# Loading the first eight expert tiles by wait values worked out on the chip

## The chip, the cores and the metric

One core of one Trainium2 chip. The metric is the device time of one execution in microseconds, as the median of repeated runs.

## The reference

The input is 32 graphs of 256 nodes with 128 features, 8192 tokens in all. A graph attention layer runs first, on the layer norm of `x`: projection by `W`, scores from the two halves of `a`, a leaky slope of 0.2, `adj == 0` masked, softmax, weighted sum, and the result is added to `x`. Then comes a mixture of experts on the layer norm of the sum:

```python
gate_logits = xf @ Wg + bg                 # [8192, 8]
top_w, top_i = jax.lax.top_k(gate_logits, TOP_K)   # TOP_K = 2
top_w = jax.nn.softmax(top_w, axis=-1)
for e in range(E):                          # 8 experts, D 128, H 512
    h = jax.nn.gelu(xf @ W1[e] + b1[e], approximate=False)
    out = out + w_dense[:, e:e + 1] * (h @ W2[e] + b2[e])
x = x + out
```

The kernel computes each expert only for the tokens that chose it: 16384 pairs of a token and an expert.

## The kernel before, in words

**Attention and routing.** Tokens are worked in `NB` = 8 batches of four graphs (1024 tokens, `BT` = 8 blocks of 128). For each batch the attention, the second layer norm and the gate are computed; VectorE finds the two chosen experts of each token, TensorE ranks the choices with triangular and all-ones matmuls (`rank`, L630 to L640), and every choice gets a row number in a DRAM table, `expert_rows`, in which each expert has a region of its own. `picks_before` is the number of choices of each expert in all batches so far.

**Scatter.** GpSimd writes the normalised rows into the table, 16 indirect DMAs a batch of 128 rows each (L369). They count on one semaphore for the even and one for the odd batches, `s_scat[0]` and `s_scat[1]`; each reaches 16 * 8 * 8 = 1024 when all of its four batches have landed.

**The tile table.** After the last batch the counts of the experts are read from PSUM (`COUNT`, the matmul at L691, the copy at L1038). VectorE rounds them up to tiles of 256 rows, takes the running sum over experts, and builds by a chain of small linked operations (L1040 to L1059; `lt` makes each wait for the one before) the table of up to 71 tiles: first row (`row_of`) and expert (`expert_of`) of each, and the row at which each expert's region ends (`fill_row`). The last of them raises `s_tab`.

**The SyncE queue at this point** (L304 to L324). SyncE waits for `s_tab`. For each expert it reads the end of the region from SBUF into a register (L305) and writes 256 rows of filler behind it by a DMA from the SBUF tile `filler` (L306), so that the open end of the last tile holds rows that go nowhere. A filled spare region behind all experts, rows from `E * RS` on, was written from the same tile at the start of the kernel (L293). Then SyncE waits for all fills (`s_filled`) and for all scatters of both parities (L311), reads 16 rows of the table into registers (L324), and issues for each tile `s` a transposing load of its rows into `xT` (L316, eight buffers, `XS`), and a load of its tags (L320), the row numbers to which its results go.

**Experts.** In the meantime ScalarE and VectorE split the weights into a high and a low fp16 half (L466, L469, L1071); TensorE waits for all of that (`s_wlo`, L696), reads the expert numbers into registers (L265), and waits for the load of tile 0. For each tile TensorE multiplies by `W1` (`hidden`, L707 to L709), ScalarE applies gelu (L544), VectorE splits the result (L1076, L1078), TensorE multiplies by `W2` three tiles later (`output`, L723 to L725), VectorE adds the bias (L1087), and GpSimd scatters the tile's 256 results to DRAM in two indirect DMAs (L381). When all have landed the two results of each token are loaded and added to `X` (L1107).

Of the kernel before, what the change touches and what calls it, by code (L numbers as in the profile page):

```python
# [19 lines left out]
I32 = mybir.dt.int32  # L20
U32 = mybir.dt.uint32
ALU = mybir.AluOpType
ACT = mybir.ActivationFunctionType
AX = mybir.AxisListType.X
RMAX = bass.bass_isa.ReduceOp.max

P = 128
# [8 lines left out]
def graph_moe(nc, x, adj, W, a, Wg, bg, W1, b1, W2, b2, out):  # L36
    B, N, D = x.shape
    E, _, H = W1.shape
    TOK = B * N
    TT = TOK // P  # L40
    GT = N // P
    G = 4
    BT = G * GT
    Q = G // 2
    NB = B // G
    C = H // P
    T = 256
    TH = T // P
    NT = (2 * TOK + E * (T - 1)) // T
    XS = 8  # L50
# [3 lines left out]
    TAB = NT + -NT % XS  # L54
    SPARE = NT - 2 * TOK // T
    RS = TOK + T
# [10 lines left out]
    rows_d = nc.dram_tensor("expert_rows", [E * RS + SPARE * T, ROW], F32).ap()  # L67
# [4 lines left out]
    with ExitStack() as ctx:  # L72
        def sb(name, shape, dt=F32):
            return ctx.enter_context(nc.sbuf_tensor(name, shape, dt))

        def sem(name):
            return ctx.enter_context(nc.semaphore(name))
# [7 lines left out]
        ones16 = sb("ones16", [P, P], BF16)  # L85
# [3 lines left out]
        region = sb("region", [P, BT, E])  # L89
        y_row = sb("y_row", [P, 2, TT], U32)  # L90
        tau = sb("tau", [P, TAB])
        filler = sb("filler", [P, SPARE * TH, ROW])
# [53 lines left out]
        picks_before16 = sb("picks_before16", [P, E], BF16)  # L146
# [7 lines left out]
        gap = sb("gap", [P, TT])  # L154
        wts = sb("wts", [P, 2, TT])

        cnt = sb("cnt", [P, E])
        cnt_i = sb("cnt_i", [P, E], I32)
        tiles = sb("tiles", [P, E])
        cum = sb("cum", [P, 4, E])  # L160
        done = sb("done", [P, TAB, E])
        donec = sb("donec", [P, TAB, E])
# [5 lines left out]
        fill_row = sb("fill_row", [P, E], I32)  # L168
# [14 lines left out]
        s_filled = sem("s_filled")  # L183
# [38 lines left out]
        s_scat = [sem("s_scat_even"), sem("s_scat_odd")]  # L222
        s_egap = sem("s_egap")
        s_cnt = sem("s_cnt")
        s_tab = sem("s_tab")
# [17 lines left out]
        s_sturn = sem("s_sturn")  # L243
# [11 lines left out]
        MISC = bank[7]  # L255
        LOGITS = MISC[:, 64:64 + BT * E]
        RANK = MISC[:, 128:128 + BT * E]
        COUNT = MISC[:, 192:192 + E]

        Z = [[bank[1], bank[2]], [bank[3], bank[4]]]  # L260
        Y = [bank[5], bank[6], bank[7], bank[0]]
# [9 lines left out]
        @block.sync  # L271
        def _(sp):

            def load_x(b):
                sp.dma_start(X[:, bass.ds(b * BT, BT), :], x_v[:, bass.ds(b * BT, BT), :]).then_inc(s_x, 16)

            def load_adj(b):
                sp.dma_start(adj_sb[:, :, :], adj_v[:, bass.ds(b * BT, BT), :]).then_inc(s_adj, 16)

            load_x(0)  # L280
            for dst, src in ((w_in[:, :], W), (wg[:, :], Wg),
                             (b1_in[0:E * C, :], b1.rearrange("e (c p) -> (e c) p", p=P))):
                sp.dma_start(dst, src).then_inc(s_wl, 16)
            load_adj(0)
            sp.wait_ge(s_x, 16)
            load_x(1)
            sp.dma_start(w1f[:, :].rearrange("p (e h) -> p e h", e=E), W1.rearrange("e d h -> d e h")
                         ).then_inc(s_w1, 16)
            sp.dma_start(w2f[:, :].rearrange("p (k d) -> p k d", d=D), W2.rearrange("e (c p) d -> p (e c) d", p=P)
                         ).then_inc(s_w2, 16)  # L290

            sp.wait_ge(s_const, 2)
            sp.dma_start(rows_d[E * RS:E * RS + SPARE * T, :].rearrange("(h p) r -> p h r", p=P),  # L293
                         filler[:, :, :]).then_inc(s_filled, 16)
            for b in range(1, NB - 1):
                sp.wait_ge(s_x, b * 16 + 16)
                load_x(b + 1)
                sp.wait_ge(s_mask, b * G)
                load_adj(b)
            sp.wait_ge(s_mask, (NB - 1) * G)  # L300
            load_adj(NB - 1)

            sp.wait_ge(s_tab, 1)
            for e in range(E):  # L304
                row = sp.value_load(fill_row[0:1, e:e + 1], min_val=0, max_val=E * RS)  # L305
                sp.dma_start(rows_d[bass.ds(row, T), :].rearrange("(h p) r -> p h r", p=P),  # L306
                             filler[:, 0:TH, :]).then_inc(s_filled, 16)
            sp.wait_ge(s_filled, 16 * (E + 1))

            for parity in range(2):  # L310
                sp.wait_ge(s_scat[parity], 16 * BT * NB)  # L311

            def load(s, row):
                if s >= XS:
                    sp.wait_ge(s_z, 2 * (s - XS) + 2)
                sp.dma_start_transpose(xT[:, s % XS, :].rearrange("p (c n) -> p c n", c=2),  # L316
                                       parts_d[bass.ds(row, T), 0:2 * D]).then_inc(s_load[s % XS], 16)
                if s >= TS:
                    sp.wait_ge(s_ysc[s % YR], 16 * TH * ((s - TS) // YR + 1))
                sp.dma_start(tag[:, s % TS, :, :], rows_d[bass.ds(row, T), D:ROW].rearrange("(h p) r -> p h r", p=P),  # L320
                             allow_slow_non_contiguous=True).then_inc(s_tag[s % TS], 16)

            for s0 in range(0, NT, ES):
                rows = nc.values_load_multi_w_load_instructions(  # L324
                    row_of[0:1, s0:min(s0 + ES, NT)], [sp.engine], min_val=0, max_val=E * RS + SPARE * T - T,
                    skip_runtime_bounds_check_because="every row of the tile table is the first of T rows")[1]
                for s in range(s0, min(s0 + ES, NT)):
                    load(s, rows[s - s0])

            for k in range(YR):  # L330
                sp.wait_ge(s_ysc[k], 16 * TH * len(range(k, NT, YR)))

            def load_y(q, k):
                for c in range(2):
                    sp.dma_start(yf[:, k, c, :, :], y_v[:, c, bass.ds(q * FT, FT), :]).then_inc(s_yl[k], 16)

            for k in range(YS):
                load_y(k, k)
            with sp.Fori(1, FC // YS) as r:
                for k in range(YS):  # L340
                    sp.wait_ge(s_fin, r * YS + (k + 1 - YS))
                    load_y(r * YS + k, k)
# [218 lines left out]
        def _(pe):  # L561
# [68 lines left out]
            def rank(j):  # L630


                pe.wait_ge(s_picks, j + 1)
                flat = picks[:, :, :].rearrange("p t e -> p (t e)")
                pe.matmul(RANK[:, :], before16[:, :], flat, start=True, stop=False)
                for t in range(1, BT):
                    pe.matmul(RANK[:, t * E:], ones16[:, :], flat[:, 0:(BT - t) * E], start=False, stop=False)
                pe.matmul(RANK[:, :].rearrange("p (t e) -> p t e", e=E), ones16[:, :],
                          picks_before16[:, :].rearrange("p (o e) -> p o e", o=1).broadcast_to([P, BT, E]),
                          start=False, stop=True).then_inc(s_rank, 1)  # L640
# [47 lines left out]
            pe.transpose(T_BANK[0:4, 0:P], wmax[:, :], ident[:, :]).then_inc(s_wmaxT, 1)  # L688
            rank(NB - 1)
            pe.wait_ge(s_pack, NB)  # L690
            pe.matmul(COUNT, ones16[:, :], picks_before16[:, :], start=True, stop=True).then_inc(s_cnt, 1)  # L691
            pe.wait_ge(s_wdiag, 1)
            pe.matmul(T_BANK[:, 256:260], ones[0:4, :], wdiag[:, :], start=True, stop=True).then_inc(s_gmax, 1)

# [44 lines left out]
        def _(dve):  # L739
            count = [0]  # L740

            def link(ins, sem_, base=0):

                count[0] += 1
                ins.then_inc(sem_, 1)
                dve.wait_ge(sem_, base + count[0])
# [165 lines left out]
            def lt(ins):  # L912
                link(ins, s_vt)
# [121 lines left out]
            lt(dve.tensor_reduce(wmax_col[:, :], T_BANK[0:4, 0:P], AX, ALU.max))  # L1035
            dve.tensor_scalar(wdiag[:, :], ident[0:4, 0:4], wmax_col[:, :], None, ALU.mult).then_inc(s_wdiag, 1)
            dve.wait_ge(s_cnt, 1)
            lt(dve.tensor_copy(cnt[:, :], COUNT))  # L1038
            scales()
            lt(dve.tensor_scalar(cnt_i[:, :], cnt[:, :], float(T - 1), None, ALU.add))  # L1040
            lt(dve.tensor_scalar(cnt_i[:, :], cnt_i[:, :], T.bit_length() - 1, None, ALU.arith_shift_right))
            lt(dve.tensor_copy(tiles[:, :], cnt_i[:, :]))
            lt(dve.tensor_copy(cum[:, 0, :], tiles[:, :]))
            for n, d in enumerate((1, 2, 4)):
                dve.tensor_copy(cum[:, n + 1, 0:d], cum[:, n, 0:d])
                lt(dve.tensor_tensor(cum[:, n + 1, d:E], cum[:, n, d:E], cum[:, n, 0:E - d], ALU.add))

            lt(dve.tensor_tensor(done[:, :, :], cum[:, 3, :].rearrange("p (o e) -> p o e", o=1).broadcast_to([P, TAB, E]),
                                 tau[:, :].rearrange("p (n o) -> p n o", o=1).broadcast_to([P, TAB, E]), ALU.is_le))
            lt(dve.tensor_reduce(tab_e[:, :], done[:, :, :], AX, ALU.add))  # L1050
            lt(dve.tensor_tensor(donec[:, :, :], done[:, :, :],
                                 tiles[:, :].rearrange("p (o e) -> p o e", o=1).broadcast_to([P, TAB, E]), ALU.mult))
            lt(dve.tensor_reduce(tab_k[:, :], donec[:, :, :], AX, ALU.add))
            lt(dve.tensor_tensor(tab_k[:, :], tau[:, :], tab_k[:, :], ALU.subtract))
            lt(dve.tensor_scalar(tab_k[:, :], tab_k[:, :], float(T), None, ALU.mult))
            lt(dve.scalar_tensor_tensor(tab_row[:, :], tab_e[:, :], float(RS), tab_k[:, :], ALU.mult, ALU.add))
            dve.tensor_copy(row_of[:, :], tab_row[:, :])
            dve.tensor_scalar(expert_of[:, :], tab_e[:, :], float(E - 1), None, ALU.min)
            dve.tensor_tensor(fill_row[:, :], cnt[:, :], region[:, 0, :], ALU.add).then_inc(s_tab, 1)  # L1059

            dve.wait_ge(s_egap, 1)
            lt(dve.tensor_scalar(wts[:, 1, :], gap[:, :], 1.0, None, ALU.add))
# [75 lines left out]
```

## Time and profile before

| | us |
|---|---|
| median of 3 runs | 528.44 (527.4 to 528.91) |
| the profiled execution | 530.93 |
| its span in the trace | 529.1 |
| mean granted TensorE clock | 0.814 |
| busy: DVE, PE, ACT, POOL | 433.6, 334.2, 313.0, 300.3 |

Times in the trace are counted from the span's start. The span is what the engines' records cover; the execution's own time is 1.8 us longer. The order of the kernel shows in the slices of the page: the attention and routing up to about 240 us, a gap of the TensorE from there to 270 us in which the last rows are scattered and the weights split, the experts up to about 484 us, the final sum behind them.

### The profile page before, as it was taken

What the parts mean: (1) busy time and instruction counts of PE and PEld (TensorE: products, weight loads), DVE (VectorE), ACT (ScalarE), POOL (GpSimd) and SP (SyncE); (2) the same over time, 40 slices, a digit from 0 to 9 for tenths busy, and PEclk for the clock granted to TensorE, in tenths of its full rate; (3) what the DMA queues carried; (4) which work ended last, traced back from release to release, by engine and by line L of the source; (5) the groups of instructions that cost most, each with busy time, mean ns of one, the idle gap of its engine ahead of it and who ended that gap; (6) DMA issues with size and microseconds to landing.
All of it is one profiled execution on the core that took longest, in us unless ns stands there. A gap on an engine that the chain in (4) does not pass through costs nothing.

```text
span 529.1 us, 12304 instructions
## 1 busy us (share of the span) xinstructions
PE 334.2 (63%) x3468; PEld 306.5 (58%) x3468; DVE 433.6 (82%) x1323; ACT 313.0 (59%) x713; POOL 300.3 (57%) x285
## 2 busy tenths in 40 slices
PE   1627749394949466240059999999999999910000
PEld 1526638293938455240049999999999999810000
DVE  5647998999998979998629999998999999900997
ACT  3547878787787848017937767767777777600000
POOL 2000017676777777776705777777777777774000
PEclk9858787977778797655569999999999999975555
DMA  8974041524414111111434655444444442112996
GB/s 258 328 166 121 0 126 42 159 73 133 126 43 132 37 55 40 52 50 51 125 56 87 106 103 112 105 94 92 96 92 95 94 96 67 48 46 80 333 345 195
DMA packets 115313, 58.98 MB, mean 111 GB/s; under 512 B 63995, under 2 KB 108960, under 8 KB 115252
## 3 DMA queue, kind: packets, MB, share of 16 engines
q1 hardware_dynamic: 97872, 36.63, 28.8%
q0 software_dynamic: 8640, 16.87, 10.3%
q10 hardware_dynamic: 8740, 4.72, 3.0%
q8 instruction: 32, 0.52, 0.4%
q14 instruction: 29, 0.24, 0.2%
HBM read 25.85 MB, written 23.94 MB: 94 GB/s over the span
## 4 chain that ended last, share of the span: by engine, by line
POOL 33%; issue 20%; PE 17%; DVE 14%; ACT 5%; DMA 2%; DVEq 1%; POOLq 1%; SPq 0%; ACTq 0%
POOL expert_out L381 23%; POOL expert_rows L369 9%; PE bank L610 5%; DVE X L1107 4%; PE bank L601 4%; ACT S L423 3%; PE bank L585 2%; PE bank L592 2%; PE bank L626 2%; DVE S L819 2%; PE bank L619 1%; ACT S L430 1%; DVEq L1107 1%; POOLq L381 1%; DVE stats L777 1%
## 5 line engine op out<-in xcount | busy, mean ns | idle before, releaser
L381 POOL DMA_INDIRECT expert_out<-y_sb,tag x142 | 157.9, 1112 | 60.6 <-issue 43.0
L544 ACT ACTIVATE S<-bank,b1T,inv 128x256 f32<-128x256 f32 x284 | 137.2, 563 | 60.2 <-PE bank L709 60.0
L369 POOL DMA_INDIRECT expert_rows<-pack_even,target_even x64 | 69.4, 1084 | 94.7 <-DVE target_even L906 76.1
L723 PE MATMUL bank<-w2h,adj_sb 128*128 x568 | 100.2, 219 | 1.2 <-DVE hl L1078 1.1
L725 PE MATMUL bank<-w2h,hl 128*128 x568 | 99.8, 219 | 0.0
L724 PE MATMUL bank<-w2l,adj_sb 128*128 x568 | 99.8, 219 | 0.0
L707 PE MATMUL bank<-xT,w1h 128*128 128x256 f16 x284 | 78.4, 276 | 29.8 <-DMA xT<-expert_rows 29.8
L1078 DVE SCALAR_TENSOR_TENSOR hl<-S,scale,adj_sb 128x1024 f16<-128x1024 f32 x71 | 91.2, 1284 | 2.5
L369 POOL DMA_INDIRECT expert_rows<-pack_odd,target_odd x64 | 69.4, 1084 | 26.8 <-issue 20.2
L708 PE MATMUL bank<-xT,w1h 128*128 128x256 f16 x284 | 78.3, 276 | 0.0
L709 PE MATMUL bank<-xT,w1l 128*128 128x256 f16 x284 | 78.3, 276 | 0.0
L1076 DVE TENSOR_SCALAR adj_sb<-S,scale 128x1024 f16<-128x1024 f32 x71 | 61.3, 864 | 18.9 <-ACT S L544 16.4
L601 PE MATMUL bank<-ident,S 128*128 128x128 f32 x128 | 27.9, 369 | 61.2 <-ACT S L430 61.2
L601 PEld LDWEIGHTS bank<-ident,S 128*128 128x128 f32 x128 | 20.5, 190 | 65.6 <-ACT S L430 65.6
L723 PEld LDWEIGHTS bank<-w2h,adj_sb 128*128 128x128 f16 x568 | 55.5, 98 | 3.7 <-issue 2.6
L724 PEld LDWEIGHTS bank<-w2l,adj_sb 128*128 128x128 f16 x568 | 55.5, 98 | 1.3
L1107 DVE SCALAR_TENSOR_TENSOR X<-wf,wts,X 128x128 f32 x128 | 35.4, 347 | 25.3 <-DMA wf<-expert_out 22.7
L725 PEld LDWEIGHTS bank<-w2h,hl 128*128 128x128 f16 x568 | 55.5, 98 | 0.0
L610 PE MATMUL bank<-h_sb,pT 128*128 128x128 f32 x256 | 46.8, 351 | 2.6 <-DVE X L841 2.0
L707 PEld LDWEIGHTS bank<-xT,w1h 128*128 x284 | 28.1, 99 | 32.7 <-issue 29.9
L610 PEld LDWEIGHTS bank<-h_sb,pT 128*128 128x128 f32 x256 | 43.5, 261 | 3.9 <-DVE X L841 2.0
L430 ACT ACTIVATE S<-S,negm 128x256 f32<-128x256 f32 x64 | 31.6, 496 | 7.0 <-DVE S L835 7.0
(153 smaller groups left out, 660.4 us busy)
## 6 DMA issues: line engine op xcount, KB each, us to landing
adj_sb<-in_adj_dram SPq DMA_DIRECT2D x8, 1024.0 KB, 6.0
wf<-expert_out SPq DMA_DIRECT2D x32, 256.0 KB, 6.0
X<-in_x_dram SPq DMA_DIRECT2D x8, 512.0 KB, 7.9
out_dram<-X ACTq DMA_DIRECT2D x16, 256.0 KB, 5.4
expert_out<-y_sb,tag POOLq DMA_INDIRECT x142, 2.6
wf<-in_L_ffn_W_dram SPq DMA_DIRECT2D x1, 2048.0 KB, 13.5
xT<-expert_rows SPq DMA_TRANSPOSE x71
tag<-expert_rows SPq DMA_DIRECT2D x71, 1.0 KB
```

What stands on the lines that cost most here:

```text
L369: pool.indirect_dma_start(rows_d[:, :], bass.IndirectOffsetOnAxis(ap=targets[b % 2][:, c, t:t + 1], axis=0), packs[b % 2][:, c, t, :], Non ...
L381: pool.indirect_dma_start(y_d[:, :], bass.IndirectOffsetOnAxis(ap=tag[:, s % TS, half, :].bitcast(U32), axis=0), y_sb[:, s % YR, half * P: ...
L544: ins = act.activation(hid[:, k, c * T:(c + 1) * T], Z[k][c // 2][:, (c % 2) * T:(c % 2 + 1) * T], ACT.Gelu, bias=b1T[:, bass.ds(e * C + c ...
L601: last = pe.transpose(PT[g % 2][:, n * N + t * P:n * N + (t + 1) * P], S[:, g * GT + t, n * P:(n + 1) * P], ident[:, :])
L610: last = pe.matmul(AR[g % 2][:, t * P:(t + 1) * P], pT[:, g, n * N + t * P:n * N + (t + 1) * P], h_sb[:, g, n, 0:D], start=(n == 0), stop= ...
L707: pe.matmul(z, hi, xT[:, s % XS, 0:T], start=True, stop=False)
L708: pe.matmul(z, hi, xT[:, s % XS, T:2 * T], start=False, stop=False)
L709: last = pe.matmul(z, lo, xT[:, s % XS, 0:T], start=False, stop=True)
L723: pe.matmul(y, hh[:, u % 4, at], hi, start=(c == 0), stop=False)
L724: pe.matmul(y, hh[:, u % 4, at], lo, start=False, stop=False)
L725: last = pe.matmul(y, hl[:, u % 4, at], hi, start=False, stop=(c == C - 1))
L1078: dve.scalar_tensor_tensor(hl[:, k, :], hid[:, s % 2, :], scale[:, 2:3], hh[:, k, :], ALU.mult, ALU.subtract).then_inc(s_split, 1)
```

## The change

TensorE also counts the choices of all batches but the last (`COUNTS[:, 1, :]`, one more matmul in the last `rank`). VectorE shifts both counts, rounding the one of all batches up to tiles and the other down to full tiles. From the running sum it works out for each of the first eight tiles whether all 256 rows come from the batches before the last, and from that a value `landed`: 1024 - 256 = 768 where they do, 1024 where they don't. SyncE waits as before for the even batches (the last even batch is the one before the last), reads the eight values into registers (with their own bounds), and waits before each of the first eight loads for the odd semaphore to reach that tile's value; each wait is followed by an increment of `s_sturn`. Tile 8 waits for 1024. The fills of the open ends are copied from the spare region of the DRAM table, as 16 pieces of 16 rows, instead of from SBUF as 256 rows.

```diff
@@ graph_moe, names
-        cnt = sb("cnt", [P, E])
-        cnt_i = sb("cnt_i", [P, E], I32)
-        tiles = sb("tiles", [P, E])
+        cnts = sb("cnts", [P, 2, E])
+        cnt = cnts[:, 0, :]
+        cnt_i = sb("cnt_i", [P, 2, E], I32)
+        both_tiles = sb("both_tiles", [P, 2, E])
+        tiles, full = both_tiles[:, 0, :], both_tiles[:, 1, :]
+        span = sb("span", [P, 2, E])
+        reached = sb("reached", [P, 2, XS, E])
+        whole = sb("whole", [P, XS])
+        landed = sb("landed", [P, XS], I32)
@@ SyncE
+            sp.wait_ge(s_filled, 16)
             sp.wait_ge(s_tab, 1)
             for e in range(E):
                 row = sp.value_load(fill_row[0:1, e:e + 1], min_val=0, max_val=E * RS)
-                sp.dma_start(rows_d[bass.ds(row, T), :].rearrange("(h p) r -> p h r", p=P),
-                             filler[:, 0:TH, :]).then_inc(s_filled, 16)
+                sp.dma_start(rows_d[bass.ds(row, T), :].rearrange("(a t) r -> a (t r)", a=16),
+                             rows_d[E * RS:E * RS + T, :].rearrange("(a t) r -> a (t r)", a=16)).then_inc(s_filled, 16)
             sp.wait_ge(s_filled, 16 * (E + 1))
 
-            for parity in range(2):
-                sp.wait_ge(s_scat[parity], 16 * BT * NB)
+            sp.wait_ge(s_scat[0], 16 * BT * NB)
+            needed = [sp.value_load(landed[0:1, s:s + 1], min_val=16 * BT * (NB - 2), max_val=16 * BT * NB)
+                      for s in range(XS)]
...
                 for s in range(s0, min(s0 + ES, NT)):
+                    if s < XS:
+                        sp.wait_ge(s_scat[1], needed[s])
+                        sp.sem_inc(s_sturn, 1)
+                    elif s == XS:
+                        sp.wait_ge(s_scat[1], 16 * BT * NB)
                     load(s, rows[s - s0])
@@ TensorE, rank
+                if j == NB - 1:
+                    pe.matmul(COUNTS[:, 1, :], ones16[:, :], picks_before16[:, :], start=True, stop=True)
@@ VectorE, tile table
-            lt(dve.tensor_copy(cnt[:, :], COUNT))
+            lt(dve.tensor_copy(cnts[:, :, :], COUNTS))
             scales()
-            lt(dve.tensor_scalar(cnt_i[:, :], cnt[:, :], float(T - 1), None, ALU.add))
-            lt(dve.tensor_scalar(cnt_i[:, :], cnt_i[:, :], T.bit_length() - 1, None, ALU.arith_shift_right))
-            lt(dve.tensor_copy(tiles[:, :], cnt_i[:, :]))
+            dve.tensor_scalar(cnt_i[:, 0, :], cnt, float(T - 1), None, ALU.add)
+            lt(dve.tensor_copy(cnt_i[:, 1, :], cnts[:, 1, :]))
+            lt(dve.tensor_scalar(cnt_i[:, :, :], cnt_i[:, :, :], T.bit_length() - 1, None, ALU.arith_shift_right))
+            lt(dve.tensor_copy(both_tiles[:, :, :], cnt_i[:, :, :]))
...
+            lt(dve.tensor_tensor(span[:, 0, :], cum[:, 3, :], tiles, ALU.subtract))
+            lt(dve.tensor_tensor(span[:, 1, :], span[:, 0, :], full, ALU.add))
+            lt(dve.tensor_tensor(reached[:, :, :, :],
+                                 span[:, :, :].rearrange("p n (o e) -> p n o e", o=1).broadcast_to([P, 2, XS, E]),
+                                 tau[:, 0:XS].rearrange("p (m n o) -> p m n o", m=1, o=1).broadcast_to([P, 2, XS, E]),
+                                 ALU.is_le))
+            lt(dve.tensor_tensor(reached[:, 0, :, :], reached[:, 0, :, :], reached[:, 1, :, :], ALU.subtract))
+            lt(dve.tensor_reduce(whole[:, :], reached[:, 0, :, :], AX, ALU.add))
+            dve.tensor_scalar(landed[:, :], whole[:, :], float(-2 * 16 * BT), float(16 * BT * NB), ALU.mult, ALU.add)
```

## Rows read from the trace of the kernel before

**Rows 1.** The page: its head and the line of busy times.
```profile
span 529.1 us, 12304 instructions
...
PE 334.2 (63%) x3468; PEld 306.5 (58%) x3468; DVE 433.6 (82%) x1323; ACT 313.0 (59%) x713; POOL 300.3 (57%) x285
```

**Rows 2.** Waits from 262 to 300 us: engine, line, releaser, total us, times, longest.
```profile
PE bank L707 <- DMA xT<-expert_rows: 29.8, 1, 29.8
POOL expert_out L381 <- DVE y_sb L1087: 17.7, 1, 17.7
```

**Rows 3.** Chain of waits, 262 to 285 us: start us, us, what.
```profile
263.70 2.30 DMA expert_rows<-pack_odd,target_odd
266.02 0.03 SPq L311
...
266.10 1.00 SPq L324
267.10 0.45 issue
...
267.65 2.65 DMA xT<-expert_rows
...
270.43 0.39 PE bank L707
...
282.32 1.56 POOL expert_out L381
```

**Rows 4.** Waits from 280 to 485 us, columns as in rows 2.
```profile
POOL expert_out L381 <- issue: 43.0, 141, 0.3
```

**Rows 5.** Stages: window, length, busy (x), PEclk, DMA share, GB/s.
```profile
249.00:262.00 13.00, 0.00 (x0) 0.00 (x0) 9.80 (x17) 12.98 (x23) 9.95 (x11) 0.50 0.48 133
...
270.40:274.20 3.80, 3.77 (x18) 2.70 (x19) 0.00 (x0) 1.84 (x4) 0.00 (x0) 0.50 0.40 70
```

**Rows 6.** SyncE's instructions at L305, L306 and L311: min/median/max ns, first and last start.
```profile
L305 SPq TENSOR_LOAD <-fill_row x8: 264/275/471, 248.3 to 256.6; - x8
...
L306 SPq FUSED_REGOPS  x8: 37/37/48, 249.1 to 257.2; - x8
...
L306 SPq DMA_DIRECT2D expert_rows<-filler x8: 372/372/412, 249.3 to 257.3; - x8
...
DMA to landing us min/median/max: 2.9/3.4/4.1
```

**Rows 7.** TensorE's register load of expert numbers, same columns.
```profile
L265 PEldq TENSOR_LOAD <-expert_of x5: 1083/1115/1292, 262.7 to 438.8; - x5
```

**Rows 8.** VectorE in order of time, 214 to 248 us: start, us, what, shapes.
```profile
214.38 0.23 DVE L860 TENSOR_TENSOR tmp<-tmp,ramp 128x64 f32<-128x64 f32 x1
214.63 0.22 DVE L861 TENSOR_REDUCE f<-tmp 128x8 f32<-128x64 f32 x1
...
242.53 0.17 DVE L1042 CAST tiles<-cnt_i 128x8 f32<-128x8 int32 x1
242.74 0.17 DVE L1043 COPY cum<-tiles 128x8 f32<-128x8 f32 x1
...
243.47 0.29 DVE L1045 COPY cum<-cum 128x4 f32<-128x4 f32 x1
243.55 0.21 DVE L1046 TENSOR_TENSOR cum<-cum 128x4 f32<-128x4 f32 x1
243.80 0.76 DVE L1048 TENSOR_TENSOR done<-cum,tau 128x576 f32<-128x576 f32 x1
244.59 0.75 DVE L1050 TENSOR_REDUCE tab_e<-done 128x72 f32<-128x576 f32 x1
```

**Rows 9.** TensorE ranking the last batch, same columns.
```profile
236.26 0.39 PE L637 MATMUL bank<-picks,ones 128*128 128x56 bf16 x7
```

**Rows 10.** SyncE's DMA issues from 267 us on, same columns.
```profile
267.65 1.33 SPq L316 DMA_TRANSPOSE xT<-expert_rows  x1
...
269.79 1.20 SPq L316 DMA_TRANSPOSE xT<-expert_rows  x1
...
271.73 1.19 SPq L316 DMA_TRANSPOSE xT<-expert_rows  x1
```

**Rows 11.** The page's DMA issues: what, engine, times, KB each, us to landing.
```profile
wf<-expert_out SPq DMA_DIRECT2D x32, 256.0 KB, 6.0
```

More of the change, by code:

```diff
@@ L257, in graph_moe @@
         RANK = MISC[:, 128:128 + BT * E]
-        COUNT = MISC[:, 192:192 + E]
+        COUNTS = MISC[:, 192:192 + 2 * E].rearrange("p (n e) -> p n e", n=2)
         Z = [[bank[1], bank[2]], [bank[3], bank[4]]]
@@ L690, in _ @@
             pe.wait_ge(s_pack, NB)
-            pe.matmul(COUNT, ones16[:, :], picks_before16[:, :], start=True, stop=True).then_inc(s_cnt, 1)
+            pe.matmul(COUNTS[:, 0, :], ones16[:, :], picks_before16[:, :], start=True, stop=True).then_inc(s_cnt, 1)
             pe.wait_ge(s_wdiag, 1)
@@ L1037, in _ @@
             dve.wait_ge(s_cnt, 1)
-            lt(dve.tensor_copy(cnt[:, :], COUNT))
+            lt(dve.tensor_copy(cnts[:, :, :], COUNTS))
             scales()
-            lt(dve.tensor_scalar(cnt_i[:, :], cnt[:, :], float(T - 1), None, ALU.add))
-            lt(dve.tensor_scalar(cnt_i[:, :], cnt_i[:, :], T.bit_length() - 1, None, ALU.arith_shift_right))
-            lt(dve.tensor_copy(tiles[:, :], cnt_i[:, :]))
-            lt(dve.tensor_copy(cum[:, 0, :], tiles[:, :]))
+            dve.tensor_scalar(cnt_i[:, 0, :], cnt, float(T - 1), None, ALU.add)
+            lt(dve.tensor_copy(cnt_i[:, 1, :], cnts[:, 1, :]))
+            lt(dve.tensor_scalar(cnt_i[:, :, :], cnt_i[:, :, :], T.bit_length() - 1, None, ALU.arith_shift_right))
+            lt(dve.tensor_copy(both_tiles[:, :, :], cnt_i[:, :, :]))
+            lt(dve.tensor_copy(cum[:, 0, :], tiles))
             for n, d in enumerate((1, 2, 4)):
@@ L1051, in _ @@
             lt(dve.tensor_tensor(donec[:, :, :], done[:, :, :],
-                                 tiles[:, :].rearrange("p (o e) -> p o e", o=1).broadcast_to([P, TAB, E]), ALU.mult))
+                                 tiles.rearrange("p (o e) -> p o e", o=1).broadcast_to([P, TAB, E]), ALU.mult))
             lt(dve.tensor_reduce(tab_k[:, :], donec[:, :, :], AX, ALU.add))
@@ L1058, in _ @@
             dve.tensor_scalar(expert_of[:, :], tab_e[:, :], float(E - 1), None, ALU.min)
-            dve.tensor_tensor(fill_row[:, :], cnt[:, :], region[:, 0, :], ALU.add).then_inc(s_tab, 1)
+            dve.tensor_tensor(fill_row[:, :], cnt, region[:, 0, :], ALU.add).then_inc(s_tab, 1)
             dve.wait_ge(s_egap, 1)
```

## The prediction, made before the changed kernel was run

> **What bounds the kernel now.** I read the stages first, then the waits of the stretch that the change touches, then its chain, then the queue of SyncE instruction by instruction. By busy time VectorE leads with 433.6 us of 529.1 [rows 1], but that is a sum over stages and says little here. The reader is to see two rows of waits [rows 2]: TensorE stands still for 29.8 us and is released by the load of the first tile, and GpSimd stands still for 17.7 us until VectorE hands it the first result. From then on GpSimd's 142 result scatters follow one another with the short issue gap of 0.3 us and nothing else between them (43.0 us in 141 gaps [rows 4]; no other wait of L381 lies behind its start). So the expert stage is a row of GpSimd instructions whose start is set by the load of tile 0: whatever moves that load moves the end of the kernel by the same amount, as long as the steps between (first matmul 270.43, first result scatter 282.32 [rows 3]) keep their length of 11.9 us.
>
> The chain [rows 3] says what sets the load now: the last scatter is issued at 263.70 and takes 2.30 us to land, SyncE is released at 266.02, reads 16 table entries (1.00), needs 0.45 more, issues the load at 267.65, it lands 2.65 later, and TensorE starts at 270.43. The change takes the first term away: only the odd semaphore's 768 is waited for. Which of the first tiles profit is decided by the inputs. Working the reference's gate on its own inputs gives expert 0 2385 rows in all and 2074 in the batches before the last. That is 8 full tiles of 256 (2048), so all of the first eight tiles are expert 0's and whole, and the rows of the last batch are in none of them. The change does what it says.
>
> TensorE could not use the load before 264.0: its register load begins at 262.7, after the weight split, and takes 1.29 [rows 7]. So 270.4 - 264.0 = 6.4 us is the most that can be won.
>
> **What SyncE does instead, step by step.** The question is what is late next, and all of it stands in one queue, SyncE's.
>
> 1. The table comes later. Linked operations of VectorE on 8 columns follow each other by 0.21 us (242.53 to 242.74), on 64 columns by 0.25 (214.38 to 214.63), on 576 by 0.79 (243.80 to 244.59); an unlinked one adds 0.08 (243.47 to 243.55) [rows 8]. Added ahead of `s_tab`: two linked on 8 columns (0.42), one on 128 (between 64 and 576: 0.25 + 64 * 0.54 / 512 = 0.32), one on 64 and a reduction of 64 (0.50), two unlinked (0.16). Sum 1.40. The extra matmul of the last `rank` lies in front of it too; seven of its kind span 0.39 us [rows 9], so at most 0.1. SyncE's first register load moves from 248.3 to 249.8. VectorE's own later work (the low halves of the weights) starts 1.4 us later, but it runs into ScalarE's pace before it ends: VectorE is busy 9.8 of 13.0 us there, ScalarE 12.98 [rows 5]. ScalarE hides it; without that cover it would be 1.5 us at TensorE's 262.7, and still under the load's time.
>
> 2. The eight fills. From the first register load (248.3) to the last fill's issue (257.3) are 9.0 us [rows 6]. Each fill keeps its register load and its DMA instruction. That one takes 0.37 us for 256 rows; for 16 pieces I take the same. The bounds are zero and 0.37 for each, so 3.0 us less at best. I take the end of no gain because none of the eight takes less than 0.37 [rows 6]. Last fill issued at 258.8.
>
> 3. The last fill's landing. Before: 2.9 to 4.1 us, median 3.4 [rows 6], from SBUF. DRAM to DRAM is not in the trace. Bounds: 2.3 us, the landing of a row scatter [rows 3], and 6.0, the loads of 256 KB from DRAM [rows 11]. I take 3.4: the size is the same 129 KB, and the engines are busy only 0.48 of the time in this stretch [rows 5], so fewer and larger pieces relieve nothing that is full. Landed at 262.2. Before, this wait ended by 257.3 + 3.4 = 260.7 and was covered by the scatters' 266.02; now nothing covers it.
>
> 4. **Eight register loads that were not there.** `needed` reads its values one by one, after the fills' wait, in the queue in which the first load stands. A value read in the fill loop costs from the start of its TENSOR_LOAD to the next line's first instruction: 256.6 to 257.2 for the last, 248.3 to 249.1 for the first [rows 6]. The loop's pace gives it finer: (257.3 - 249.3) / 7 = 1.14 us a turn, less 0.37 for the DMA and some 0.2 for what stands between, leaves 0.57. Eight of them are 4.6 us. Bounds: from below one TENSOR_LOAD for all as at L324, 1.00 us [rows 3]; from above 0.8 each, 6.4. I take 4.6 because these are the same call with the same kind of bounds checks as L305. Done at 266.8.
>
> 5. As before: table load and its tail, 266.10 to 267.65 = 1.55 us [rows 3]. 268.4. Then a wait on a value and a semaphore increment ahead of each load: the one such instruction in the chain takes 0.03 and is followed by a gap of 0.05 [rows 3], so 0.15 for the pair. The first load is issued at 268.5, against 267.65 before.
>
> At 266.02 the scatters have landed anyway. The new wait values would be reached long before SyncE asks for them, and so would the old ones: the partial wait decides nothing, and what is left is **0.9 us of delay**. Behind the first load each further one comes 0.15 later than 2.0 us after its forerunner (267.65, 269.79, 271.73 [rows 10]). TensorE works on each of the first tiles at a granted clock of 0.50, the 1.2 GHz level: 18 matmuls, one and a half tiles, take 3.8 us [rows 5], 2.5 us a tile, so it doesn't catch up. Queued behind the new waits on SyncE are only tile loads; tile 8's wait for 1024 is long fulfilled.
>
> Sum: +1.5 (table later) +4.6 (register loads) +3.4 and 9.0 for fills that were partly hidden, against the 5.3 us by which the scatters' landing (266.02) stood behind the fills' (260.7): 1.5 + 4.6 + 0.15 - 5.3 = +0.9 us. On the profiled execution's span that is 530.0, on its own time 530.93 + 0.9 = 531.8; that execution lay 2.5 us above the median of 528.44, so I put the difference on the median: **529.3 us**.
>
> A rule of the Trainium skill speaks against the change at step 4. The trace has 0.26 to 0.47 us for a register load from SBUF on SyncE [rows 6]. DMA: Bandwidth & Descriptors, section "Latency and other measured facts", gives a floor of about 600 ns for one; by that page the eight loads alone would be 8 * (0.60 - 0.28) = 2.6 us dearer, an estimate from its figure, and the sum +3.5 us. The trace disagrees for loads with a DMA issue between them; back to back none is in it.
>
> **The rivals.**
>
> - *Register loads back to back are dearer (slower).* In the fill loop a DMA issue stands between two value reads and may hide part of a read. The mechanism sits in `needed`, its price is at most the exposed first read's 0.8 us each [rows 6], so 6.4 instead of 4.6, +1.8: 2.7 us slower in all, 531.1. It decides from 0.66 us a value, where the total passes 1.6 us. For it: the first read, exposed, took 0.8. Against: the median TENSOR_LOAD of the eight is 0.275, and the later turns leave 0.57 a value.
> - *The fills land later (slower).* DRAM read and DRAM write in one transfer, all reading the same 132 KB. At 6.0 us [rows 11]: +2.6, in all 3.5, 531.9; it decides from 4.1 us, the longest fill of before. Against: half the size, and idle engines.
> - *The register loads run together (faster).* If eight reads cost about what L324's sixteen do, 1.0 us, the first load is issued at 262.2 + 1.0 + 1.55 + 0.15 = 264.9: 2.7 us faster, 525.7. For it: one TENSOR_LOAD of 16 registers takes 1.00. Against: each value here has a load, a register operation and an assertion of its own, in order.
> - *All goes well (faster by up to 6.4).* Also cheap fill issues and a landing of 2.3: TensorE's 264.0 is then the limit, 522.0. It needs three favourable bounds at once.
>
> **How the numbers follow.** About 0.3%, 1.6 us, is what a measurement of this kernel can tell from no change. Forecast case (0.0 to 1.6 slower, with landings of 2.5 to 4.1 us): 0.55. Dear register loads 0.14, late fills 0.10, with parts of either mixing into the forecast case's upper edge: slower 0.25 in all. Loads together or cheap issues 0.13, all well 0.04: faster 0.17. The rest, 0.58, is no change; it takes in small gains down to -1.6 as well. The forecast's own range is 528.4 to 530.1; the range that should hold the time 8 times in 10 reaches to the slower cases' 531.9 and to the loads run together at 525.7, and leaves out the last.
>
> **What would show it.** In the changed profile: SyncE's first L305 at about 249.8; the last fill issued at 258.8; eight TENSOR_LOADs of `landed` beginning at 262.2 and ending at 266.8 at a pace of 0.57; the first transposing load issued about 268.5 and TensorE's first expert matmul about 271.3; no wait for a scatter anywhere in SyncE's queue; GpSimd's first L381 about 283.2 and its 141 gaps unchanged. I am wrong if the pace of those TENSOR_LOADs is under 0.25 or over 0.66 us, if the last fill lands outside 2.3 to 4.1 us, or if the interval from the first expert matmul to the first L381 is not 11.9 us.

## The result and the profile after

The changed kernel takes 530.38 us (median of 18 runs, 528.53 to 533.5) against 528.44 of the kernel before (median of 18 runs with it). The ratio is 1.0038, with a 95% interval of 1.0021 to 1.0055: slower by 2.0 us, between 1.1 and 2.9. The forecast was 0.9 us slower and 529.3. The time lies in the wide range (525.7 to 531.9) and 0.3 us above the narrow one (528.4 to 530.1). The change is about twice as large as forecast, and at 0.38% it lies just beyond the 0.3% that were counted as no change, the outcome that the chances favoured.

The profiled execution has a span of 527.5 us, shorter than the 529.1 of [rows 1]. That is no gain of the change: the attention stage, which it doesn't touch, happened to be 3.2 us shorter. So every comparison here is counted from a mark that all kernels have and that no edit moves against the routing before it: the start of VectorE's last low half of the weights. In every trace below it stands 22.7 us behind VectorE's last row numbers of the routing (`target_odd`; at 239.16 before and 235.97 after). First its row before, then after (VectorE in order of time: start, us, what).

```profile
261.87 0.69 DVE L1071 TENSOR_TENSOR w2l<-bank,w2h 128x512 f16<-128x512 f32 x1 [0.53 <-ACT bank L469]
```

```profile
258.67 0.69 DVE L1097 TENSOR_TENSOR w2l<-bank,w2h 128x512 f16<-128x512 f32 x1 [0.53 <-ACT bank L482]
```

The waits of the changed kernel, 260 to 300 us, answer to [rows 2] (engine, line, releaser, total us, times, longest):

```profile
PE bank L722 <- DMA xT<-expert_rows: 31.2, 1, 31.2
POOL expert_out L394 <- DVE y_sb L1113: 19.0, 1, 19.0
```

TensorE waits 1.4 us longer for the first tile (29.8 before), GpSimd 1.3 us longer for its first result (17.7 before). The loss is where the change is, ahead of the first tile load. The chain of waits of the same stretch (start, us, what) shows what took the place of the scatters' landing in [rows 3]:

```profile
256.95 3.12 DMA expert_rows<-expert_rows
260.09 0.28 SPq L318
260.43 0.16 SPq L318
...
260.70 0.26 SPq L318
...
263.96 0.26 SPq L318
264.25 0.15 SPq L318
...
264.50 0.99 SPq L332
...
265.70 2.82 DMA xT<-expert_rows
...
268.65 0.39 PE bank L722
```

The landing of the last fill, then eight register reads in 264.50 - 260.09 = 4.4 us, the table read, the load. No scatter stands in it. The instructions of the fill loop and of the reads (min/median/max ns, first and last start) answer to [rows 6]:

```profile
L313 SPq DMA_DIRECT2D expert_rows<-expert_rows x8: 526/530/685, 247.7 to 257.0; - x8
...
DMA to landing us min/median/max: 2.5/2.9/3.3
...
L318 SPq TENSOR_LOAD <-landed x8: 261/262/283, 260.1 to 264.0; - x8
```

Put side by side, in us behind the mark (the forecast's clock is that of the profile before, so 261.87 is taken off its times):

| | before | forecast | after |
|---|---|---|---|
| first register read for the fills | -13.6 | -12.1 | -11.9 |
| last fill issued | -4.5 | -3.1 | -1.7 |
| last fill landed | -0.5 | 0.3 | 1.4 |
| eight values read | | 4.9 | 5.8 |
| first tile load issued | 5.8 | 6.6 | 7.0 |
| first expert matmul | 8.6 | 9.4 | 10.0 |
| first result scatter | 20.4 | 21.3 | 22.2 |
| last result scatter | 220.3 | | 222.1 |
| end of the span | 267.3 | | 268.8 |

### The profile page after: what moved, and what is told of

Read it like the earlier page. It is cut to its first block, busy times and chain, and to the rows that moved or that the text cites. A ratio compares the mean times of both kernels' runs of the same rounds, so it can differ in the third digit from the quotient of the medians.

```text
span 527.5 us, 12347 instructions
## 1 busy us (share of the span) xinstructions
PE 331.5 (63%) x3469; PEld 303.0 (57%) x3469; DVE 433.8 (82%) x1330; ACT 312.6 (59%) x713; POOL 300.6 (57%) x285
## 2 busy tenths in 40 slices
DMA packets 113393, 58.98 MB, mean 112 GB/s; under 512 B 63995, under 2 KB 106912, under 8 KB 113204
## 3 DMA queue, kind: packets, MB, share of 16 engines
q1 hardware_dynamic: 95952, 36.63, 29.8%
## 4 chain that ended last, share of the span: by engine, by line
PE 45%; DVE 19%; issue 9%; POOL 8%; ACT 5%; SPq 3%; DMA 2%; DVEq 1%; POOLq 0%
POOL expert_out L394 8%; PE bank L623 5%; PE bank L722 5%; PE bank L724 4%; PE bank L723 4%; DVE X L1133 4%; PE bank L739 4%; PE bank L738 4%; PE bank L740 4%; PE bank L614 4%; ACT S L436 3%; PE bank L639 3%; PE bank L598 2%; PE bank L605 2%; PE bank L632 2%
## 5 line engine op out<-in xcount | busy, mean ns | idle before, releaser
L623 PE MATMUL bank<-h_sb,pT 128*128 128x128 f32 x256 | 44.1, 335 | 2.6 <-DVE X L856 2.0
L623 PEld LDWEIGHTS bank<-h_sb,pT 128*128 128x128 f32 x256 | 40.9, 247 | 3.9 <-DVE X L856 2.1
L1113 DVE SCALAR_TENSOR_TENSOR y_sb<-bank,inv,b_rep 128x256 f32<-128x256 f32 x71 | 33.9, 479 | 2.0 <-PE bank L740 1.6
## 6 DMA issues: line engine op xcount, KB each, us to landing
wf<-in_L_ffn_W_dram SPq DMA_DIRECT2D x1, 2048.0 KB, 12.5
```

The costliest lines, as they stand in the source:

```text
L623: last = pe.matmul(AR[g % 2][:, t * P:(t + 1) * P], pT[:, g, n * N + t * P:n * N + (t + 1) * P], h_sb[:, g, n, 0:D], start=(n == 0), stop= ...
```

## The experiments

Every time is given as the ratio to the kernel before, timed beside it, with its 95% interval, and in us of 528.4. Four groups were timed apart, each with its own runs of the kernel before: e1 to e4, e5 to e8, e9 and e10, e11 and e12. Times of traces are again counted from the mark.

**e1: the partial waits made full.** Does the new wait win anything?

```diff
-                        sp.wait_ge(s_scat[1], needed[s])
+                        sp.wait_ge(s_scat[1], 16 * BT * NB)
```

> The changed kernel with its eight values still read into registers, but each of the first eight loads waiting for the constant 1024 (all odd batches landed) instead of its value. I count from the start of the last low half of the weights, a mark that the change doesn't touch: before, the first tile load was issued 5.8 us behind it and the first expert matmul began 8.6 us behind it; in the changed kernel 7.0 and 10.0. Theory A (the partial wait decides nothing, since the scatters have landed before SyncE gets there): same as the changed kernel, 530.4 within 0.5 us, first load 7.0 us behind the mark. Theory B (the partial wait does win time and something else loses more): 1 to 3 us slower than the changed kernel.

Measured: 1.0035 (1.0013 to 1.0057), +1.8 us; first load issued at 7.3, first matmul at 10.2. As theory A has it and against B: a kernel that waits for all scatters is as fast as the changed one. The partial wait wins nothing in the place where it stands.

**e2: no reads, full wait.**

```diff
-            needed = [sp.value_load(landed[0:1, s:s + 1], min_val=16 * BT * (NB - 2), max_val=16 * BT * NB)
-                      for s in range(XS)]
...
-                        sp.wait_ge(s_scat[1], needed[s])
+                        sp.wait_ge(s_scat[1], 16 * BT * NB)
```

> The changed kernel without the eight register reads and with the wait for all odd batches; the work of VectorE on the values and the fills from DRAM stay. Theory A (the reads stand on the path with 4.4 us, and behind them the scatters' landing is next): the first load is issued where the scatters set it, 5.8 to 6.1 us behind the mark, and the time is that of before, 528.4 to 529.0. Theory C (the loss comes from the fills out of DRAM or from VectorE's longer table, not from the reads): stays at 530.0 to 530.8.

Measured: 0.9976 (0.9959 to 0.9992), 1.3 us *less* than before. Theory C is out, and theory A's direction holds, but it put the time at that of before. In the trace the first load is issued at 4.6 and the first matmul begins at 7.6, against 5.8 and 8.6 before. The mark and the chain of this kernel show what was missed:

```profile
259.65 0.69 DVE L1095 TENSOR_TENSOR w2l<-bank,w2h 128x512 f16<-128x512 f32 x1 [0.53 <-ACT bank L480]
```

```profile
261.76 2.30 DMA expert_rows<-pack_odd,target_odd
264.07 0.02 SPq L336
264.15 0.04 SPq L322
264.24 2.85 DMA xT<-expert_rows
267.22 0.39 PE bank L720
```

Between the scatter's landing and the load [rows 3] has 1.5 us of table read; here it is 0.2. The wait for the odd scatters now stands behind the table read in SyncE's queue, so the read lies beside the landing. That is an edit of its own, hidden in the change.

**e11: that edit alone,** on the kernel before.

```diff
-            for parity in range(2):
-                sp.wait_ge(s_scat[parity], 16 * BT * NB)
...
+                if s0 == 0:
+                    for parity in range(2):
+                        sp.wait_ge(s_scat[parity], 16 * BT * NB)
+                        sp.sem_inc(s_sturn, 1)
                 for s in range(s0, min(s0 + ES, NT)):
```

> The kernel before with one edit: SyncE waits for the two scatter semaphores behind the read of the 16 table entries instead of ahead of it (with the increment of s_sturn after each, as in the changed kernel). Nothing of the wait values is in it. Theory A (the gain of e2 over before, 1.2 us, is the table read moved beside the scatters' landing): the first load is issued 4.6 us behind the mark instead of 5.8, first matmul 7.4 to 7.6, 1.0 to 1.3 us less than before. Theory J (e2 gained otherwise, by the fills out of DRAM): same as before.

Measured: 0.9989 (0.9968 to 1.001), -0.6 us, which the runs can't tell from nothing. The trace has the first load at 4.3 (5.8 before), the first matmul at 7.3 (8.6 before) and the last result scatter at 219.1 (220.3 before), 1.2 to 1.4 us earlier, as A expects and J doesn't. The mechanism is shown in the trace, the gain in the time isn't.

**e3: fills from SBUF again.**

```diff
-                sp.dma_start(rows_d[bass.ds(row, T), :].rearrange("(a t) r -> a (t r)", a=16),
-                             rows_d[E * RS:E * RS + T, :].rearrange("(a t) r -> a (t r)", a=16)).then_inc(s_filled, 16)
+                sp.dma_start(rows_d[bass.ds(row, T), :].rearrange("(h p) r -> p h r", p=P),
+                             filler[:, 0:TH, :]).then_inc(s_filled, 16)
```

> The changed kernel with the open ends filled from SBUF as before (256 rows each). The DMA instruction took 0.53 us from DRAM and 0.37 from SBUF, landing 2.9 against 3.4 us. Theory A (all of it on SyncE's path): the eight issues give back 8 * 0.16 = 1.3 us, the landing takes 0.5 of it, so 0.8 us less than the changed kernel, 529.6, the first load 6.2 us behind the mark. Theory D (fill issues are hidden): same as the changed kernel, 530.4.

Measured: 1.0025 (1.0002 to 1.0047), +1.3 us, between the two theories and not apart from either. In the trace the last fill is issued 1.2 us earlier, at -2.9, and lands at 1.3, as in the changed kernel (1.4); the first load is at 7.0 in both. Its chain of waits:

```profile
255.58 4.26 DMA expert_rows<-filler
259.85 0.29 SPq L318
```

The row of its eight fill issues says that this last one took the longest:

```profile
DMA to landing us min/median/max: 2.7/3.3/4.3
```

The issue is dearer from DRAM (0.53 for 0.37) and the landing of the last cheaper (3.12 for 4.26). At this pace the two cancel; theory A's saving of 0.8 us at the first load isn't there. Theory D's number came out, but not its reason: the issues aren't hidden, the longer landing takes their saving away.

**e4: the eight values by one load instruction.**

```diff
-            needed = [sp.value_load(landed[0:1, s:s + 1], min_val=16 * BT * (NB - 2), max_val=16 * BT * NB)
-                      for s in range(XS)]
+            needed = nc.values_load_multi_w_load_instructions(
+                landed[0:1, 0:XS], [sp.engine], min_val=16 * BT * (NB - 2), max_val=16 * BT * NB)[1]
```

> The changed kernel with the eight values read by one load instruction of eight registers instead of eight, their bounds still asserted. Theory A (each read waits for itself; 0.28 us of load each, the rest register operations that stay): one load of about 0.7 us and eight pairs of a register operation and an assertion at 0.2 to 0.25 us, 2.5 us in all against 4.4, so 1.9 us less than the changed kernel, 528.5. If the assertions cost nothing: 3.7 us less, 526.7. Theory B2 (the reads are not what is late): same as the changed kernel.

Measured: 0.999 (0.9973 to 1.0007), -0.5 us. Theory A holds; the reads take 2.7 us for its 2.5, as the chain of this kernel shows:

```profile
260.88 0.56 SPq L318
261.51 0.16 SPq L318
261.78 0.15 SPq L318
...
263.54 0.98 SPq L332
264.64 0.04 SPq L324
264.73 2.70 DMA xT<-expert_rows
```

One load takes 0.56 for eight registers, against eight of 0.26, and the eight register operations with their assertions follow at 0.25 each: 2.7 us from 260.88 to 263.54 instead of 4.4. The mark of this kernel is 259.69, so the first load is at 5.0 and the first matmul at 7.9.

**e10: the reads of the changed kernel moved ahead of the fills' wait.**

```diff
-            sp.wait_ge(s_filled, 16 * (E + 1))
-
-            sp.wait_ge(s_scat[0], 16 * BT * NB)
...
+                if s0 == 0:
+                    sp.wait_ge(s_filled, 16 * (E + 1))
+                    sp.wait_ge(s_scat[0], 16 * BT * NB)
                 for s in range(s0, min(s0 + ES, NT)):
```

> The changed kernel with one edit: the waits for the fills and the even batches moved behind the eight single reads and the table read, ahead of the first tile load. Reads then lie beside the last fill's landing. The last fill is issued 1.7 us ahead of the mark, the reads end 4.4 + 1.1 later at about 4.4 behind it, the fills have landed by 1.4. First load at 4.6 instead of 7.0, first matmul 7.4 instead of 10.0: 2.5 us less than the changed kernel, 527.9, and 0.5 to 1.0 less than before.

Measured: 0.9991 (0.9966 to 1.0016), -0.5 us. The first load is at 5.2 and the first matmul at 8.1, 0.6 and 0.7 later than expected: the eight reads start at -1.15 and the table read at 3.94, so they take 5.1 us for the 4.4 that I had put in. The loss is gone, but the reads alone end at 4.9, no earlier than the scatters' landing at about 4.5.

**e5 to e8: everything ahead of the fills' wait.** In e5 region ends, wait values and table are each read by one load instruction, the first ahead of the fills and the others between their issue and their wait; the bounds check of the region ends falls away, and the fills come from SBUF.

```diff
+            ends = nc.values_load_multi_w_load_instructions(
+                fill_row[0:1, 0:E], [sp.engine], min_val=0, max_val=E * RS,
+                skip_runtime_bounds_check_because="an end lies within its expert's region")[1]
             for e in range(E):
-                row = sp.value_load(fill_row[0:1, e:e + 1], min_val=0, max_val=E * RS)
+                row = ends[e]
```

together with the diffs of e3, e4 and e10.

> The changed kernel with its wait values kept, but all register reads taken out of the stretch behind the fills: the eight region ends by one load instruction ahead of the fills, the eight wait values and the 16 table entries by one each behind the last fill's issue and ahead of the waits; fills from SBUF. The mark is the start of the last low half of the weights. Theory A (reads behind the fills' wait are what ate the gain): fills issued between 11.3 and 7.3 us ahead of the mark, reads done 3.5 ahead, fills landed 2.9 ahead, first tile load issued about 2.7 us ahead of the mark (before: 5.8 behind it, changed kernel: 7.0 behind). TensorE's own register load ends at +2.1 and then sets the start: first matmul at 2.2 instead of 8.6, so 6.4 us less than before, 522.2. Theory E (the tile loads collide with the row scatters that still run until +3.1 and with the weight split): a gain of 2 to 5 us only. Theory F (something else than the tile load is late by then): no gain over before.

> The kernel of e5 without the eight wait values: the first tile load waits for all odd batches. VectorE's work on the values stays. Theory A: the scatters' landing, 4.2 to 4.4 us behind the mark, sets the first load at 4.5, first matmul at 7.4, so 1.2 us less than before as in e2, 527.4. The difference to e5 (5.2 us) is what the partial wait is worth once nothing hides it. Theory G (the gain of e5 comes from early reads and not from the partial wait): the same time as e5.

In e7 TensorE reads its expert numbers before it waits for the split:

```diff
-            pe.wait_ge(s_wlo, 2 * E)
...
                     es.update(zip(range(s, NT), experts(pe, s, min(ES, NT - s))))
+                    if s == 0:
+                        pe.wait_ge(s_wlo, 2 * E)
```

> The kernel of e5, and TensorE reads its 16 expert numbers ahead of its wait for the weight split instead of behind it (1.3 us). Theory A (in e5 TensorE's own read is the last on the path): first matmul at about 0.9 us behind the mark, 1.3 us less than e5, 520.9. If the gelu table and ScalarE's start are next: less than 0.5 us under e5.

> The kernel before with the odd semaphore's wait for the first eight tiles at the constant 768, which these inputs allow, 1024 from tile 8 on, the reads placed as in e5 and e7; no values worked out on VectorE, no eight reads of them, no waits on registers. Theory A (in e7 the values' cost, 1.6 us of VectorE and 2.5 us of reads, is hidden wholly): the same time as e7, 520.9, within 0.8. If the later table or the reads still cost: up to 2 us less than e7.

| | ratio (95%) | us | first load | first matmul | last result scatter |
|---|---|---|---|---|---|
| e5 | 0.991 (0.9887 to 0.9933) | -4.8 | 0.6 | 4.1 | 216.0 |
| e6, full wait | 0.9987 (0.997 to 1.0004) | -0.7 | 4.7 | 7.5 | 219.3 |
| e7, TensorE's read early | 0.9912 (0.989 to 0.9935) | -4.6 | 0.1 | 3.2 | 215.4 |
| e8, constant 768, no values | 0.9893 (0.9871 to 0.9915) | -5.7 | -1.2 | 2.2 | 214.2 |

e5 against e6 is the partial wait with the reads out of its way: 3.4 us in the first matmul, 4.1 in the time. Theory G falls. The idea of the change is sound on these inputs; its reads, where they stood, ate it. But e5 missed its forecast by 1.9 us at the first matmul and 1.6 in the time, and e7, forecast at 520.9, won nothing more in the time, because the first load was not where I had put it. The mark and the chain of e5:

```profile
259.86 0.69 DVE L1100 TENSOR_TENSOR w2l<-bank,w2h 128x512 f16<-128x512 f32 x1 [0.53 <-ACT bank L485]
```

```profile
252.48 0.37 SPq L316
...
253.03 7.23 DMA expert_rows<-filler
...
260.28 0.03 SPq L341
...
260.46 3.40 DMA xT<-expert_rows
...
263.99 0.39 PE bank L725
```

The reads that paced the fill loop are gone, and the last fill lands 7.23 us after its issue; the forecast had allowed 4.4. The row of the eight:

```profile
DMA to landing us min/median/max: 3.1/4.6/7.2
```

It was 2.9, 3.4 and 4.1 at a pace of 1.14 [rows 6]. Fills from SBUF issued 0.55 to 0.7 us apart queue up: one by one, the landings of e5 take 3.1, 3.7, 4.0, 4.3, 5.0, 5.5, 6.1 and 7.2 us, so one fill lands about every 1.2 us although they are issued twice as fast. At 1.14 the loop of the kernel before was just slow enough to keep the last landing short.

Theory E is not refuted by this: the gain lies within its 2 to 5 us, and the first load itself takes 3.1 to 3.7 us in e5, e8, e9 and e12, where it goes out while row scatters still run, against 2.65 to 2.85 in the kernels whose load goes out behind them. That is up to 1.0 us beside what the fills cost.

e8 missed its forecast of the same time as e7 in the trace: without the values' work on VectorE the table is ready earlier, the last fill is issued at -8.4 (e7: -6.8), and the first matmul comes 1.0 us earlier. So the values aren't free even with all reads moved; in the time the two intervals overlap.

**e9: e7 with the fills from DRAM,** the changed kernel's own 16 pieces; and **e12: e7 once more.**

> The kernel of e7 (one read each for region ends, wait values and table, all ahead of the fills' wait; TensorE's read ahead of the weight split) with the fills copied from DRAM in 16 pieces as in the changed kernel. In e7 the eight fills from SBUF were issued in 4.6 us, but the last landed 6.8 us after its issue and held the first tile load at 0.1 us behind the mark. Theory H (256 pieces a fill can't be moved as fast as they are issued; 16 pieces can): last fill issued 5.5 to 6 ahead of the mark, landed 3.1 later, first load about 1.2 ahead (set by the reads), first matmul 1.5 to 1.8 behind the mark against 3.2: 1.5 us less than e7. Theory I (the late landing is the traffic of the row scatters, whatever the pieces): same as e7.

> The kernel of e7 once more, in one call with the kernel before, to see whether its 0.9912 stands apart from the 0.9874 of e9, which differs from it only in where the fills come from. Theory H (256 pieces a fill move slower than they are issued, and the first load waits for them): 0.989 to 0.993 again, first matmul 3.2 behind the mark against 2.2. Theory K (the two are the same, the ratios differ by chance): about 0.988.

e9: 0.9874 (0.9852 to 0.9897), 6.7 us less than before and the lowest ratio of all, with an interval that overlaps e8's. e12: 0.9941 (0.9921 to 0.9961), 3.1 us less than before, with e7 the second reading of the same kernel. Theory K's 0.988 lies outside both their intervals, and e12 lies outside H's 0.989 to 0.993 as well. The two readings of one kernel differ by 0.0029 and e7 from e9 by 0.0038, so the times alone settle little; the traces say more. The mark and the chain of e9:

```profile
259.07 0.69 DVE L1101 TENSOR_TENSOR w2l<-bank,w2h 128x512 f16<-128x512 f32 x1 [0.53 <-ACT bank L485]
```

```profile
253.41 0.52 SPq L316
253.97 0.54 SPq L318
254.54 0.18 SPq L318
...
256.63 0.97 SPq L332
257.71 0.03 SPq L341
...
257.90 3.11 DMA xT<-expert_rows
261.24 0.39 PE bank L724
```

The landing of its eight fills:

```profile
DMA to landing us min/median/max: 2.9/3.4/3.8
```

The fills land within 3.8 us although they are issued 0.7 apart, the chain no longer passes through them but through the reads, and the first load goes out 1.2 us ahead of the mark, the first matmul at 2.2 (forecast 1.5 to 1.8; e7: 3.2, e12: 4.6). Theory I falls: beside the same row scatters these fills land in time. So the part of the change that did nothing in its own kernel (e3) is worth 1.1 to 2.5 us of the first matmul here. How much of that reaches the end isn't settled. GpSimd's last result scatter, in e9 and in e12:

```profile
474.40 0.98 POOL L397 DMA_INDIRECT expert_out<-y_sb,tag  x1 [0.30 <-issue]
```

```profile
475.07 0.98 POOL L397 DMA_INDIRECT expert_out<-y_sb,tag  x1 [0.31 <-issue]
```

It stands 215.3 us behind the mark in e9 and 216.5 in e12 (mark at 258.56), but 215.4 in e7: from the first result scatter to the last e9's trace needs 201.3 us, the others 199.7 to 200.1.

The fills of e9 differ from those of e7 in two things at once, 16 pieces for 256 and DRAM for SBUF as the source; no run has one without the other, so theory H is shown for the pair and not for the number of pieces. What holds the SBUF fills up is open too. The section "Rules for kernel authors" of DMA: Bandwidth & Descriptors in the Trainium skill says of loads from a flat DRAM region that the shape of the SBUF tile decides at build time whether the same bytes go as 16 large descriptors or as 128 small ones. The fills are writes into DRAM, but their count behaves like that: the page of the changed kernel has 113393 DMA packets for 115313 before, 1920 fewer, which is eight times 256 - 16.

## Why the prediction came out as it did

*What bounds.* Right: the first tile load sets the end. First matmul +1.4, first result scatter +1.7, last result scatter +1.8, end of the span +1.5 us.

*Step 1, the table.* +1.65 measured (-13.57 to -11.92) for 1.5. The weight split didn't move, its cover held.

*Step 2, the fills' issue.* This is the step that failed. I took 0.37 us for each DMA instruction, as from SBUF, and bounded it only from below; it took 0.53, and 0.69 the first time (0.41 before). The seven that stand ahead of the last fill's issue are the 1.2 us by which the fill loop is longer (10.2 for 9.0).

*Step 3, the landing.* 3.12 for 3.4, within the bounds. But I put the last landing at 3.4, the median of the kernel before, while the last fill from SBUF took 4.0 there and 4.26 in e3. The fills of the kernel before had landed at 261.3, not 260.7, and for a change that kept them in SBUF the term would have been 0.9 us too low. That it came out within 0.3 is in part luck.

*Step 4, eight reads.* 4.4 for 4.6, each 0.26 for the load and 0.54 a value. The rival with dearer reads back to back fell: they are no dearer than in the loop. With it falls the estimate by the Trainium skill's floor of about 600 ns for a register load (DMA: Bandwidth & Descriptors, "Latency and other measured facts"): back to back, loads of one register from SBUF on SyncE took 0.26 to 0.28 us, and one for eight registers 0.56 (e4). The rival of reads that run together fell too; it takes an instruction of its own (e4), and then the bounds checks remain.

*Step 5, the tail.* 1.2 us (264.50 to 265.70) for 1.7: with the wait and the increment behind the table read, 0.21 us lie between its end and the load, where 0.55 lay before. What the 0.45 of them was that went, no run shows. Steps 1 and 2 together were 1.35 us too low (last fill issued at -3.07 forecast, at -1.72 measured), steps 3, 4 and 5 too high by 0.3, 0.2 and 0.5; 0.4 is left at the first load.

*The carry.* I held the 11.9 us from the first matmul to the first result scatter fixed; it was 12.2. The load took 2.82 for 2.65 as well. TensorE's clock accounts for it by its rows (window, length, busy of each engine, clock). The kernel before has 18 matmuls in the 3.8 us at the lower level [rows 5], and then:

```profile
274.20:282.30 8.10, 7.87 (x94) 7.00 (x92) 7.38 (x9) 6.32 (x14) 0.00 (x0) 0.99 0.45 67
```

The changed kernel:

```profile
268.60:274.50 5.90, 5.85 (x28) 4.07 (x29) 1.82 (x2) 3.40 (x7) 0.00 (x0) 0.51 0.39 70
274.50:280.80 6.30, 6.30 (x84) 5.92 (x83) 5.47 (x8) 4.86 (x11) 0.00 (x0) 1.00 0.27 44
```

27 matmuls run at the 1.2 GHz level instead of 18 before the clock rises to 2.4. The interval goes with that number in the other traces too: 11.9 us with 15 to 21 such matmuls (e4, e8, e9, e10, e12), 12.0 with 22 or 23 (e2, e5, e6), 12.2 with 24 to 27 (e1, e3, e11); only e7, where the second tile came late, has 12.5. It is no part of the mechanism of the change: e11, without any of it, has 12.2, and e4, with all of it, 11.9. The prediction named an interval other than 11.9 as a sign of being wrong; by that sign it was, by 0.3 us.

*"The partial wait decides nothing."* Right, by e1. What it would be worth with the reads out of its way I had priced only as rivals, at 2.7 us less than before for reads that run together and 6.4 at most. Against before, e4 gave -0.5, e5 -4.8 and e9 -6.7 us.

*The sum.* 0.9 forecast; 1.4 at the first matmul and 2.0 in the runs (1.1 to 2.9). Of the 1.1 us between 0.9 and 2.0, step 2 accounts for 1.2 and step 1 for 0.15, the later steps take back 1.0, and the carry and the load's longer landing add 0.5; the rest, some 0.3, is within the interval of the runs.

## What to carry to other kernels

A wait made finer is worth only what the next thing in the same queue leaves of it: list everything between the wait and the instruction that it guards, and move register reads ahead of the waits before touching the waits. Read several registers with one load instruction (e4: 2.7 us for 4.4). A transfer whose landing was covered has to be priced again by its last and slowest landing once the cover goes, and at the pace at which it is then issued.

## What the hardware showed that was not expected

- A DMA of 16 pieces of 8 KB from DRAM to DRAM costs SyncE more to issue than one of 256 pieces of 516 bytes from SBUF: 0.53 against 0.37 us.
- SBUF fills issued 0.6 instead of 1.14 us apart land up to 7.2 instead of 4.1 us after their issue, the landing growing from fill to fill; the DRAM fills, 0.7 apart, land within 3.8.
- One load instruction of eight registers takes 0.54 to 0.56 us in e4 and e9, eight of one register 0.26 each, and the register operation and assertion for one bounds check 0.25. Right behind fills from SBUF the same load of eight took 1.13 to 1.30 us (e5, e7, e12). The wait values in e12 and in e9:

```profile
L318 SPq TENSOR_LOAD <-landed x1: 1165/1165/1165, 252.4 to 252.4; - x1
```

```profile
L318 SPq TENSOR_LOAD <-landed x1: 537/537/537, 254.0 to 254.0; - x1
```
